# Four strip buffers of each sense and an XOR turn in a two-layer graph attention kernel

## The chip, the cores and the metric

The kernel runs on one core of one Trainium2 chip. The metric is the device time of one execution in microseconds (us), as the median of a few executions. Engines are named as the profile names them: PE is TensorE, with PEld its weight loads, DVE is VectorE, ACT is ScalarE, POOL is GpSimd, and SP is SyncE, which here only issues DMAs; SPq is its queue.

## The reference

Two layers of graph attention over N = 4096 nodes, width D = 512, H = 8 heads of F = 64. Both use one adjacency `adj` of 4096 x 4096 int32 (symmetric, some 0.4% ones). Each layer's result is added to its input and normalised by rows.

```python
def _L0_gnn_ref(h, adj, W, a):
    hp = jnp.einsum('nd,hdf->hnf', h, W)
    f_src = jnp.einsum('hnf,hf->hn', hp, a_src)
    f_dst = jnp.einsum('hnf,hf->hn', hp, a_dst)
    e = jax.nn.leaky_relu(f_src[:, :, None] + f_dst[:, None, :], ALPHA)
    e = jnp.where(adj[None] > 0, e, NEG_FILL)
    att = jax.nn.softmax(e, axis=-1)
    out = jnp.einsum('hij,hjf->hif', att, hp)
    ...
    return jax.nn.elu(out)

def _L1_gnn_ref(x1, x2, v, adj):
    ...
    scores = jnp.einsum('hnd,hmd->hnm', q, k)
    scores = jnp.where(adj > 0, scores, NEG_FILL)
    attn = jax.nn.softmax(scores, axis=-1)
    out = jnp.einsum('hnm,hmd->hnd', attn, vv)
    return out.transpose(1, 0, 2).reshape(n, -1)

x = _layernorm(x + _L0_gnn_ref(x, adj, L0_gnn_W, L0_gnn_a), axis=-1)
x = _layernorm(x + _L1_gnn_ref(x, L1_gnn_x2, L1_gnn_v, adj), axis=-1)
```

## The kernel before

A first block prepares weights, the source and destination terms of layer 0, and the mask of node block 0. The second block, which the change touches, is a row of 75 **slots**, T = 0 to 74. Nodes are cut into NB = 8 blocks of 512 queries. Slot T does one head of layer 0 (called gat) for block T // 8, head T % 8, while T < 64; and one head of layer 1 (att) ten slots later (LAG = 10), so att runs in slots 10 to 73. In every slot an inner counter k runs over 16 pairs of key tiles (256 keys each).

For a pair of gat, ACT makes `steps` (L1082, two activations), DVE ANDs them with the edges `adjT` into `mpos` (L1193) and XORs that with the edges into `mneg` (L1199), and PE gathers both against `uw` (L1020). `steps`, `mpos` and `mneg` have rings of four, so ACT may be about three pairs ahead of DVE and PE. For a pair of att, PE makes scores plus mask (L984, L1003, L1004, the mask from `nmT`), ACT the exponent `E` (L1093), DVE a low part `plo` (L1205), and PE weighs `vs` (L1038).

**Strips.** The edges of the next node block have to be turned, and while a block runs (slots 0 to 55) each slot makes two strips of it, n = 2T and 2T + 1, of 256 keys x 512 queries; 112 in all. A strip goes through six steps, each on its own engine queue:
- SP `load_adj(n)` (L665, DMA L669): 512 KB of int32 into `adj_s`;
- POOL `mask_half` (L777, L781): compares with 0 into the bf16 `adj_n`;
- PE `adj_half` (L947, L955): eight transposes into the one PSUM bank `psA`, at k = 2 (even strip) and k = 12 (odd strip), after the strip before has left the bank (`strip_made`);
- ACT `strip_copy` (L1110, L1115): `psA` times EDGE = 2.0 into the fp8 tile `strip`, at k = 5 and k = 15;
- DVE `strip_turned` (L1217, L1221): `strip_no` = 1 - strip / 2, at k = 7 and k = 15;
- SP `store_strip` (L671, DMAs L674 and L676): both tiles to DRAM, from where `load_adjT` and `load_nmT` read them a block later.

`adj_s`, `adj_n`, `strip` and `strip_no` have one buffer each. So POOL's mask of strip n waits until PE has turned strip n - 1 (`adjps_ready`), the load of n + 1 waits for the mask of n (`adjn_ready`), and ACT's copy of strip n waits until the DMA of strip n - 1 has landed in DRAM (`strip_out`).

**SP** issues in program order (L710 to L764). For each quarter c of a slot: key and value loads of att, then `load_uw` for the next head, which waits for the gather of pair 4c + 3; `load_kv`; `store_v` and `store_kT`; at c = 0 the load of strip 2T + 1; at c = 1 the store of strip 2T and the load of strip 2T + 2; at c = 3 the store of strip 2T + 1; after c = 3 `load_src`.

**POOL** runs `head` (L892): the sums of the head before (`gat_sums`, `gat_divide`), `kv_tile`, `gat_elu`, `kv_tile`, the mask of strip 2T + 1, `kv_tile`, shifts, the mask of strip 2T + 2, `kv_tile`. The four `kv_tile` per slot (L783, keys and values split in high and low halves) are there in slots 0 to 7 alone; in these slots ACT squares keys (L1125), DVE reduces and copies them (L1209, L1215), PE turns them (L1048). `gat_elu` waits for ACT's `elu_part` (L1105) at k = 6, right after the strip copy at k = 5; `gat_divide` for DVE's reciprocal at k = 3 (L1284). After slots 1 and 2 DVE makes the mask of block 0 (`not_allowed`, L1225). Slot 8 and 9 form the queries of the first att block (`x_plus_g`, `rstd_step`, `q_low`, `make_shift` on POOL).

Of the kernel before, what the change touches and what calls it, by code (L numbers as in the profile page):

```python
# [68 lines left out]
def bass_gat_then_masked_attention(  # L69
# [72 lines left out]
    with ExitStack() as whole:  # L142
# [351 lines left out]
        with ExitStack() as main:  # L494
            HALF = IB // 2
            HB = SUB * F1
            nmT = sb(main, "nmT", [P, NT, IB], F8)
            adj_s = sb(main, "adj_s", [P, SUB, HALF], I32)
            adj_n = sb(main, "adj_n", [P, SUB, HALF], BF16)
            strip = sb(main, "strip", [P, 2, IB], F8)  # L500
            strip_no = sb(main, "strip_no", [P, 2, IB], F8)
            uw = sb(main, "uw", [P, NT, 2 * UW], F16)
            kT = sb(main, "kT", [P, N], F16)
            vs = sb(main, "vs", [P, NT, 2 * F1], F16)
# [75 lines left out]
            adjT_in = named("adjT_in", 8)  # L580
            nmT_in = named("nmT_in", 8)
            nm0_made = sem(main, "nm0_made")
            adj_in = sem(main, "adj_in")
            adjn_ready = sem(main, "adjn_ready")
            adjps_ready = sem(main, "adjps_ready")
            strip_made = sem(main, "strip_made")
            strip_no_made = sem(main, "strip_no_made")
            strip_out = sem(main, "strip_out")
            strip_no_out = sem(main, "strip_no_out")
# [58 lines left out]
            with nc.Block() as block:  # L648

                @block.sync  # L650
                def _(sp):
# [13 lines left out]
                    def load_adj(n):  # L665

                        b, h = n // 2 // H + 1, n // 2 % H
                        at = h * IB + n % 2 * HALF
                        sp.dma_start(adj_s[:], adj_b[b, :, :, at : at + HALF]).then_inc(adj_in, 16)  # L669

                    def store_strip(n):  # L671
                        b, t = n // 2 // H + 1, n // 2 % H * 4 + n % 2 * 2
                        sp.wait_ge(strip_made, n + 1)
                        sp.dma_start(adjT_d[b, :, t : t + 2, :], strip[:]).then_inc(strip_out, 16)  # L674
                        sp.wait_ge(strip_no_made, n + 1)
                        sp.dma_start(nmT_d[b, :, t : t + 2, :], strip_no[:]).then_inc(strip_no_out, 16)  # L676

                    def load_adjT(s, c):
                        sp.wait_ge(strip_out, 16 * (2 * (s.gb * H + c) + 2))
                        sp.wait_ge(mneg_made, s.T * PAIRS + 2 * c + 2)  # L680
                        sp.dma_start(rows4(adjT, c), adjT_d[s.gb + 1, :, c * 4 : (c + 1) * 4, :]).then_inc(adjT_in[c], 16)

# [17 lines left out]
                        sp.dma_start(kT_d[:, :, j * 2 * P : (j + 1) * 2 * P].rearrange("h p n -> p h n"), kT_s[:, j % 2]).then_inc(kT_out[j % 2], 16)  # L700

                    load_adj(0)
                    load_src(0)
                    for c in range(4):
                        load_uw(0, c)
# [4 lines left out]
                    for T in range(SLOTS + 1):  # L710
                        s = slot(T)
                        turned = s.gat and s.gat_next and s.gh == H - 1
                        masked = s.att and s.ah == H - 1 and s.ab < NB - 1
                        if T == LAG - 1:
                            for i in range(2):
                                sp.wait_ge(kT_out[i], 16 * (NT // 4))
                                sp.wait_ge(vv_out[i], 16 * (NT // 4))
                        for c in range(4):
                            if s.att_next:
                                if masked:  # L720
                                    load_nmT(s, 2 * c)
# [24 lines left out]
                            if c == 0 and 2 * T + 1 < STRIPS:  # L746
                                sp.wait_ge(adjn_ready, 2 * T + 1)
                                load_adj(2 * T + 1)
                            if c == 1 and 2 * T < STRIPS:
                                store_strip(2 * T)  # L750
                            if c == 1 and 2 * T + 2 < STRIPS:
                                sp.wait_ge(adjn_ready, 2 * T + 2)
                                load_adj(2 * T + 2)
                            if c == 1 and s.att and s.ah == 1 and s.ab < NB - 1:
                                sp.wait_ge(xa_ready, s.ab + 1)
                                sp.wait_ge(q_lo, (s.ab + 1) * SUB)
                                sp.dma_start(X1[:], x_b[s.ab + 1]).then_inc(x_in2, 16)
# [8 lines left out]
                    sp.wait_ge(strip_out, 16 * STRIPS)  # L766
                    sp.wait_ge(strip_no_out, 16 * STRIPS)

                @block.gpsimd
                def _(pool):  # L770
# [5 lines left out]

                    def mask_half(T, half):  # L777
                        n = T * 2 + half
                        hold(adj_in, n * 16 + 16)
                        hold(adjps_ready, n)  # L780
                        nc.gpsimd.tensor_scalar(adj_n[:], adj_s[:], 0.0, None, ALU.is_gt).then_inc(adjn_ready, 1)  # L781

                    def kv_tile(t):  # L783

# [148 lines left out]

                    nc.gpsimd.memset(mhalf[:], -0.5).then_inc(consts, 1)
                    nc.gpsimd.memset(phalf[:], 0.5).then_inc(consts, 1)
                    nc.gpsimd.memset(vs[:], 0.0).then_inc(v_ones, 1)
                    hold(v_ones, 1)
                    nc.gpsimd.memset(vv[:, :, :, :, F : F + 1], 1.0).then_inc(v_ones, 1)
                    hold(consts, 2)
# [6 lines left out]
                def _(pe):  # L946
                    def adj_half(s, half):  # L947
# [4 lines left out]
                            pe.wait_ge(qT_ready, s.A + 2)  # L952
                        for t in range(2):
                            for r in range(SUB):
                                last = nc.tensor.transpose(psA[:, t, r, :], adj_n[:, r, t * P : (t + 1) * P], identb[:])  # L955
                        last.then_inc(adjps_ready, 1)

                    def q_step(s):
# [115 lines left out]
                def _(act):  # L1074
# [35 lines left out]
                    def strip_copy(s, half):  # L1110
                        n = s.T * 2 + half
                        act.wait_ge(adjps_ready, n + 1)
                        need(act, strip_no_made, n)
                        need(act, strip_out, n * 16)
                        act.activation(strip[:].rearrange("p t n -> p (t n)"), psA.rearrange("p t s n -> p (t s n)"), ACT.Copy, scale=EDGE, saturate=False).then_inc(strip_made, 1)  # L1115

                    def scaled(which, rows, r, ready):
                        act.activation(
# [60 lines left out]
                def _(dve):  # L1179
                    def words(t):  # L1180

                        return t.bitcast(I32)
# [33 lines left out]

                    def strip_turned(s, half):  # L1217
                        n = s.T * 2 + half
                        dve.wait_ge(strip_made, n + 1)
                        need(dve, strip_no_out, n * 16)  # L1220
                        nc.vector.tensor_scalar(  # L1221
                            strip_no[:].rearrange("p t n -> p (t n)"), strip[:].rearrange("p t n -> p (t n)"), -1.0 / EDGE, 1.0, ALU.mult, ALU.add, saturate=False
                        ).then_inc(strip_no_made, 1)

                    def not_allowed(part):  # L1225
# [108 lines left out]
```

## Time and profile before

| | us |
|---|---|
| median of 3 runs | 3649.92 (3644.22 to 3650.77) |
| the profiled execution | 3640.63 |
| its span, first to last instruction | 3638.8 |
| first block, up to the first DMA of the slots | 212.5 |
| slots 0 to 9, without att | 212.5 to about 603 |
| slots with gat and att (10 to 63) | about 603 to 3285 |
| last slots, att alone | 3285 to 3638.8 |
| PE busy | 3332.9 (92%) |
| ACT, DVE, POOL busy | 2797.6, 2589.4, 1376.7 |

A view by windows gives the busy time of each engine in stretches of the span; the waits say which engine stood idle, before which instruction, and what it was released by; the timeline lists instructions in order of time with the idle time before them in square brackets. The copy of the sums, `wallU` (L1098), comes at k = 1 of each slot from 1 on and marks the slots: it starts at 251.88, 288.98, 327.36, 370.15, 405.33, 442.23, 475.80, 512.20, 553.13 and 602.91 us for slots 1 to 10. "Slot" with a time means from one of these marks to the next.

### The profile page before, as it was taken

What the parts mean: (1) busy time and instruction counts of PE and PEld (TensorE: products, weight loads), DVE (VectorE), ACT (ScalarE), POOL (GpSimd) and SP (SyncE); (2) the same over time, 40 slices, a digit from 0 to 9 for tenths busy, and PEclk for the clock granted to TensorE, in tenths of its full rate; (3) what the DMA queues carried; (4) which work ended last, traced back from release to release, by engine and by line L of the source; (5) the groups of instructions that cost most, each with busy time, mean ns of one, the idle gap of its engine ahead of it and who ended that gap; (6) DMA issues with size and microseconds to landing.
All of it is one profiled execution on the core that took longest, in us unless ns stands there. A gap on an engine that the chain in (4) does not pass through costs nothing.

```text
span 3638.8 us, 148268 instructions
## 1 busy us (share of the span) xinstructions
PE 3332.9 (92%) x65921; PEld 2498.2 (69%) x65921; DVE 2589.4 (71%) x3698; ACT 2797.6 (77%) x3751; POOL 1376.7 (38%) x1110
## 2 busy tenths in 40 slices
PE   4956776999899999999899999999999999999998
PEld 3446665777677767777677767776777767776665
DVE  4558775777777777777677777777777777666665
ACT  3456667888888888888888888888888888886654
POOL 3557773333433334334333353334433332223100
PEclk9977778999999999999999999999999999999999
DMA  5477873445444444444454544444444434322221
GB/s 179 147 226 204 231 232 121 140 124 160 131 150 128 146 123 144 148 134 151 121 156 124 156 131 143 137 139 136 143 147 132 141 110 125 99 79 81 77 68 46
DMA packets 308703, 501.36 MB, mean 138 GB/s; under 512 B 27352, under 2 KB 162520, under 8 KB 308056
## 3 DMA queue, kind: packets, MB, share of 16 engines
q1 hardware_dynamic: 308064, 491.88, 44.8%
q8 instruction: 519, 8.50, 1.0%
q14 instruction: 120, 0.98, 0.1%
HBM read 419.95 MB, written 71.83 MB: 135 GB/s over the span
## 4 chain that ended last, share of the span: by engine, by line
PE 69%; issue 8%; ACT 6%; POOL 5%; DMA 3%; DVE 2%; SPq 1%; POOLq 0%; ACTq 0%; DVEq 0%
PE ps_all L1020 20%; PE ps_all L1038 18%; PE ps_all L1003 12%; PE ps_all L1004 10%; PE ps_all L984 6%; ACT steps L1082 3%; ACT E L1093 2%; PE ps_all L1002 2%; DMA adj_s<-in_adj_dram 1%; DMA adjT_scratch<-strip 1%; POOL qq L876 1%; PE ps_all L955 1%; ACT qq L1135 1%; PE ps_all L967 1%; DVE mneg L1199 1%
## 5 line engine op out<-in xcount | busy, mean ns | idle before, releaser
L1205 DVE TENSOR_TENSOR plo<-E 128x1024 f16<-128x1024 f32 x1024 | 1295.3, 1266 | 730.7 <-PE ps_all L1038 515.2
L1093 ACT ACTIVATE E<-ps_all,shift_h 128x1024 f32<-128x1024 f32 x1024 | 1139.4, 1113 | 484.7 <-PE ps_all L1004 436.1
L1082 ACT ACTIVATE steps<-src_bc,dst_up 128x512 fp8e4<-128x512 f32 x2048 | 1347.6, 712 | 17.8 <-DMA src_bc<-src_scratch 14.0
L1038 PE MATMUL ps_all<-vs,E 128*128 128x65 f16 x16384 | 897.8, 195 | 5.1 <-DVE plo L1205 4.1
L1020 PEld LDWEIGHTS ps_all<-uw,mpos 128*128 128x128 fp8e4 x16384 | 651.7, 100 | 338.4 <-issue 72.8
L1038 PE MATMUL ps_all<-vs,plo 128*128 128x65 f16 x8192 | 864.3, 192 | 0.9 <-issue 0.9
L1038 PEld LDWEIGHTS ps_all<-vs,E 128*128 128x128 bf16 x16384 | 811.7, 98 | 43.7 <-DVE plo L1205 5.2
L1020 PE MATMUL ps_all<-uw,mpos 128*128 128x65 f16 x16384 | 692.5, 196 | 119.6 <-DVE mpos L1193 108.7
L1003 PE MATMUL ps_all<-qT,kT 128*128 128x512 f16 x2048 | 786.4, 384 | 0.0
L1004 PE MATMUL ps_all<-nmT,maskI 128*128 128x512 fp8e4 x2048 | 782.3, 382 | 0.0
L1038 PEld LDWEIGHTS ps_all<-vs,plo 128*128 128x128 f16 x8192 | 767.5, 100 | 1.0 <-issue 1.0
L1020 PE MATMUL ps_all<-uw,mneg 128*128 128x65 f16 x16384 | 697.9, 197 | 28.1 <-DVE mneg L1199 25.3
L1193 DVE TENSOR_TENSOR mpos<-steps,adjT 128x256 int32<-128x256 int32 x1024 | 514.6, 503 | 172.0 <-ACT steps L1082 145.4
L781 POOL TENSOR_SCALAR adj_n<-adj_s 128x1024 bf16<-128x1024 int32 x112 | 366.2, 3270 | 707.8 <-PE ps_all L955 646.2
L1020 PEld LDWEIGHTS ps_all<-uw,mneg 128*128 128x128 fp8e4 x16384 | 593.8, 100 | 38.3 <-DVE mneg L1199 35.7
L1199 DVE TENSOR_TENSOR mneg<-adjT,mpos 128x256 int32<-128x256 int32 x1024 | 613.9, 600 | 5.5
L1003 PEld LDWEIGHTS ps_all<-qT,kT 128*128 128x128 f16 x2048 | 199.0, 97 | 310.9 <-issue 191.0
L984 PE MATMUL ps_all<-qT,kT 64*128 64x512 f16 x1732 | 266.7, 387 | 79.1 <-ACT E L1093 78.5
L1004 PEld LDWEIGHTS ps_all<-nmT,maskI 128*128 128x128 bf16 x2048 | 201.0, 98 | 141.3 <-issue 3.3
L818 POOL TENSOR_TENSOR num<-wallU,fac 128x260 f32<-128x260 f32 x128 | 132.9, 1057 | 336.9 <-ACT wallU L1098 327.2
L1115 ACT ACTIVATE strip<-ps_all 128x1024 fp8e4<-128x1024 bf16 x112 | 113.7, 1015 | 89.6 <-DMA adjT_scratch<-strip 84.8
L836 POOL TENSOR_SCALAR elu<-elu 128x256 f32<-128x256 f32 x64 | 77.5, 1211 | 270.3 <-ACT elu L1108 270.3
(113 smaller groups left out, 2170.4 us busy)
## 6 DMA issues: line engine op xcount, KB each, us to landing
uw<-uw_scratch SPq DMA_DIRECT2D x256, 520.0 KB, 4.0
vs<-v_scratch SPq DMA_DIRECT2D x256, 260.0 KB, 4.2
kT<-kT_scratch SPq DMA_DIRECT2D x256, 256.0 KB, 3.3
adj_s<-in_adj_dram SPq DMA_DIRECT2D x112, 512.0 KB, 5.1
uw_scratch<-uws SPq DMA_DIRECT2D x16, 1040.0 KB, 5.0
src_bc<-src_scratch SPq DMA_DIRECT2D x64, 256.0 KB, 4.2
adjT_scratch<-strip SPq DMA_DIRECT2D x112, 128.0 KB, 3.9
nmT_scratch<-strip_no SPq DMA_DIRECT2D x112, 128.0 KB, 3.6
```

The costliest lines, as they stand in the source:

```text
L781: nc.gpsimd.tensor_scalar(adj_n[:], adj_s[:], 0.0, None, ALU.is_gt).then_inc(adjn_ready, 1)
L818: nc.gpsimd.tensor_tensor(to[:], wallU[:, k], fac[:, k, :, h : h + 1].to_broadcast([P, SUB, F1]), ALU.mult).then_inc(num_chain, 1)
L984: nc.tensor.matmul(dst, kT[rows, jt * P : (jt + 1) * P], qT[rows, i, t, :], start=True, stop=False)
L1003: nc.tensor.matmul(dst, kT[:, jt * P : (jt + 1) * P], qT[:, i, 1 - t, :], start=False, stop=False)
L1004: last = nc.tensor.matmul(dst, maskI[:], nmT[:, jt, :], start=False, stop=True)
L1020: last = nc.tensor.matmul(psU[k][:, r, :], masks[:, p % RING, at], uw[:, 2 * p + t, col : col + F1], start=(p == 0 and t == 0 and r == 0 a ...
L1038: last = nc.tensor.matmul(psO[:, r, :], w, vs[:, jt, half * F1 : (half + 1) * F1], start=(jt == 0 and r == 0 and n == 0), stop=(jt == NT - ...
L1082: last = act.activation(steps[:, p % RING, t, :], src_bc[:, s.i, :], ACT.Relu, bias=dst_up[:, jt, s.gh : s.gh + 1], scale=STEP_UP, saturat ...
L1093: act.activation(E[:, g % RING, :], psS[g % 2], ACT.Exp, bias=shift_h[:, s.i : s.i + 1], scale=SCALE).then_inc(e_ready, 1)
L1193: nc.vector.tensor_tensor(words(mpos[:, p % RING, :]), words(steps[:, p % RING].rearrange("p t n -> p (t n)")), edges(p), ALU.bitwise_and) ...
L1199: nc.vector.tensor_tensor(words(mneg[:, p % RING, :]), edges(p), words(mpos[:, p % RING, :]), ALU.bitwise_xor).then_inc(mneg_made, 1)
L1205: nc.vector.tensor_tensor(plo[:, g % 2, :], E[:, g % RING, :], Ehi[:, g % RING, :], ALU.subtract).then_inc(plo_done, 1)
```

## The change

The single tiles become rings. `adj_s` and `adj_n` get two buffers each, `strip` and `strip_no` four (RING = 4), with a semaphore for each buffer of the DMAs. The mask of strip n waits for PE to have turned strip n - 2, ACT's copy of strip n for the DMA of strip n - 4, and strips are loaded one strip earlier: two before slot 0, and in each slot 2T + 2 and 2T + 3 at the places where 2T + 1 and 2T + 2 stood. DVE's turn is no longer 1 - strip / 2 in fp8 but an XOR of 256 words with a tile `every` that holds EDGE everywhere, so the complement has 2.0 where it had 1.0 (it is multiplied with -2^100, and any such score's exponent is zero). POOL fills `every` ahead of the slots. `load_adjT` waits for its two strips one after the other. `psA` remains one bank, and no engine's order of steps changes but for the loads.

```diff
@@
-            adj_s = sb(main, "adj_s", [P, SUB, HALF], I32)
-            adj_n = sb(main, "adj_n", [P, SUB, HALF], BF16)
-            strip = sb(main, "strip", [P, 2, IB], F8)
-            strip_no = sb(main, "strip_no", [P, 2, IB], F8)
+            adj_s = sb(main, "adj_s", [P, 2, SUB, HALF], I32)
+            adj_n = sb(main, "adj_n", [P, 2, SUB, HALF], BF16)
+            strip = sb(main, "strip", [P, RING, 2, IB], F8)
+            strip_no = sb(main, "strip_no", [P, RING, 2, IB], F8)
+            every = sb(main, "every", [P, 2 * IB], F8)
@@
                     def load_adjT(s, c):
-                        sp.wait_ge(strip_out, 16 * (2 * (s.gb * H + c) + 2))
+                        for n in (2 * (s.gb * H + c), 2 * (s.gb * H + c) + 1):
+                            sp.wait_ge(strip_out[n % RING], n // RING * 16 + 16)
@@
                     load_adj(0)
+                    load_adj(1)
                     load_src(0)
@@
-                            if c == 0 and 2 * T + 1 < STRIPS:
+                            if c == 0 and 2 * T + 2 < STRIPS:
                                 sp.wait_ge(adjn_ready, 2 * T + 1)
-                                load_adj(2 * T + 1)
+                                load_adj(2 * T + 2)
@@
-                            if c == 1 and 2 * T + 2 < STRIPS:
+                            if c == 1 and 2 * T + 3 < STRIPS:
                                 sp.wait_ge(adjn_ready, 2 * T + 2)
-                                load_adj(2 * T + 2)
+                                load_adj(2 * T + 3)
@@
                     def mask_half(T, half):
                         n = T * 2 + half
-                        hold(adj_in, n * 16 + 16)
-                        hold(adjps_ready, n)
-                        nc.gpsimd.tensor_scalar(adj_n[:], adj_s[:], 0.0, None, ALU.is_gt).then_inc(adjn_ready, 1)
+                        hold(adj_in[half], T * 16 + 16)
+                        hold(adjps_ready, n - 1)
+                        nc.gpsimd.tensor_scalar(adj_n[:, half], adj_s[:, half], 0.0, None, ALU.is_gt).then_inc(adjn_ready, 1)
@@
+                    nc.gpsimd.memset(every[:], EDGE).then_inc(consts, 1)
                     nc.gpsimd.memset(vs[:], 0.0).then_inc(v_ones, 1)
@@
                         act.wait_ge(adjps_ready, n + 1)
-                        need(act, strip_no_made, n)
-                        need(act, strip_out, n * 16)
+                        need(act, strip_no_made, n - RING + 1)
+                        need(act, strip_out[n % RING], n // RING * 16)
@@
                         dve.wait_ge(strip_made, n + 1)
-                        need(dve, strip_no_out, n * 16)
-                        nc.vector.tensor_scalar(
-                            strip_no[:].rearrange("p t n -> p (t n)"), strip[:].rearrange("p t n -> p (t n)"), -1.0 / EDGE, 1.0, ALU.mult, ALU.add, saturate=False
+                        need(dve, strip_no_out[n % RING], n // RING * 16)
+                        nc.vector.tensor_tensor(
+                            words(strip_no[:, n % RING].rearrange("p t n -> p (t n)")),
+                            words(strip[:, n % RING].rearrange("p t n -> p (t n)")), words(every[:]), ALU.bitwise_xor,
                         ).then_inc(strip_no_made, 1)
```

## Rows read from the trace of the kernel before

**Rows 1.** Windows: stretch, length, PE, PEld, DVE, ACT, POOL busy, clock, DMA share, GB/s

```profile
212.50:251.90 39.40, 22.66 (x544) 21.56 (x544) 24.66 (x42) 26.31 (x43) 22.25 (x19) 0.76 0.85 272
251.90:289.00 37.10, 27.49 (x560) 25.75 (x560) 27.88 (x43) 24.60 (x42) 27.83 (x28) 0.73 0.80 212
289.00:327.40 38.40, 24.85 (x560) 22.94 (x560) 34.53 (x46) 24.85 (x42) 29.64 (x26) 0.82 0.73 214
327.40:370.20 42.80, 26.21 (x560) 24.48 (x560) 33.77 (x46) 24.73 (x42) 30.85 (x26) 0.76 0.76 197
370.20:405.30 35.10, 27.08 (x560) 25.30 (x560) 27.36 (x43) 24.54 (x41) 26.68 (x26) 0.71 0.80 231
405.30:442.20 36.90, 26.56 (x560) 24.59 (x560) 29.75 (x46) 24.62 (x41) 27.27 (x26) 0.77 0.82 226
442.20:475.80 33.60, 25.67 (x560) 23.55 (x560) 28.09 (x42) 24.64 (x41) 26.37 (x26) 0.80 0.85 243
475.80:512.20 36.40, 26.33 (x560) 24.04 (x560) 29.73 (x46) 24.63 (x41) 27.67 (x26) 0.77 0.90 259
...
699.50:2891.00 2191.50, 2121.55 (x44543) 1607.20 (x44540) 1634.55 (x2385) 1851.54 (x2469) 824.00 (x642) 0.99 0.46 140
```

**Rows 2.** Waits of ACT, 212.5 to 553.1 us: total, times, longest

```profile
ACT strip L1115 <- DMA adjT_scratch<-strip: 84.8, 14, 12.4
...
ACT strip L1115 <- PE ps_all L955: 4.8, 2, 2.4
```

**Rows 3.** Waits of DVE, 251.9 to 512.2 us

```profile
DVE mpos L1193 <- ACT steps L1082: 33.6, 20, 5.0
DVE rdu L1284 <- POOL num L822: 10.2, 6, 2.5
```

**Rows 4.** Waits of POOL, 212.5 to 553.1 us

```profile
POOL adj_n L781 <- DMA adj_s<-in_adj_dram: 40.4, 10, 5.5
POOL elu L836 <- ACT elu L1108: 32.5, 8, 5.8
```

**Rows 5.** Waits, 605 to 2890 us, all engines

```profile
POOL adj_n L781 <- PE ps_all L955: 640.9, 40, 18.0
DVE plo L1205 <- PE ps_all L1038: 426.0, 518, 3.3
...
PE ps_all L1020 <- DVE mneg L1199: 13.4, 15, 1.7
```

**Rows 6.** Timeline of ACT, slots 0 and 6: start, duration, instruction, [idle before <- releaser]

```profile
248.51 1.02 ACT L1115 ACTIVATE strip<-ps_all 128x1024 fp8e4<-128x1024 bf16 x1 [3.42 <-DMA adjT_scratch<-strip]
...
454.23 1.02 ACT L1115 ACTIVATE strip<-ps_all 128x1024 fp8e4<-128x1024 bf16 x1 [5.99 <-DMA adjT_scratch<-strip]
...
472.43 1.02 ACT L1115 ACTIVATE strip<-ps_all 128x1024 fp8e4<-128x1024 bf16 x1 [2.39 <-PE ps_all L955]
```

**Rows 7.** Timeline of ACT, slot 8

```profile
522.70 1.02 ACT L1115 ACTIVATE strip<-ps_all 128x1024 fp8e4<-128x1024 bf16 x1 [5.01 <-DMA adjT_scratch<-strip]
```

**Rows 8.** Timeline at the first slot, SP's queue, POOL and ACT

```profile
212.51 0.37 SPq L669 DMA_DIRECT2D adj_s<-in_adj_dram  x1
...
212.59 3.56 POOL L936 MEMSET vs<- 128x4160 f16 x1
...
217.25 2.77 POOL L781 TENSOR_SCALAR adj_n<-adj_s 128x1024 bf16<-128x1024 int32 x1 [0.71 <-DMA adj_s<-in_adj_dram]
...
218.79 3.78 ACT L1082 ACTIVATE steps<-src_bc,dst_up 128x512 fp8e4<-128x512 f32 x6 [13.97 <-DMA src_bc<-src_scratch]
```

**Rows 9.** The turn L1221 by its line: duration in ns, min/median/max

```profile
L1221 DVE TENSOR_SCALAR strip_no<-strip x112: 677/685/1755, 236.3 to 2895.1; 128x1024 fp8e4<-128x1024 fp8e4 x112
```

**Rows 10.** Timeline of DVE and POOL, 361 to 364 us

```profile
361.17 1.15 POOL L796 TENSOR_TENSOR XA<-E,XA 128x512 f16<-128x512 f32 x1
361.28 1.32 DVE L1193 TENSOR_TENSOR mpos<-steps,adjT 128x256 int32<-128x256 int32 x1
...
363.82 0.41 DVE L1193 TENSOR_TENSOR mpos<-steps,adjT 128x256 int32<-128x256 int32 x1
```

More of the change, by code:

```diff
@@ L582, in bass_gat_then_masked_attention @@
             nm0_made = sem(main, "nm0_made")
-            adj_in = sem(main, "adj_in")
+            adj_in = named("adj_in", 2)
             adjn_ready = sem(main, "adjn_ready")
@@ L587, in bass_gat_then_masked_attention @@
             strip_no_made = sem(main, "strip_no_made")
-            strip_out = sem(main, "strip_out")
-            strip_no_out = sem(main, "strip_no_out")
+            strip_out = named("strip_out", RING)
+            strip_no_out = named("strip_no_out", RING)
             x_in2 = sem(main, "x_in2")
@@ L668, in load_adj @@
                         at = h * IB + n % 2 * HALF
-                        sp.dma_start(adj_s[:], adj_b[b, :, :, at : at + HALF]).then_inc(adj_in, 16)
+                        sp.dma_start(adj_s[:, n % 2], adj_b[b, :, :, at : at + HALF]).then_inc(adj_in[n % 2], 16)
                     def store_strip(n):
@@ L673, in store_strip @@
                         sp.wait_ge(strip_made, n + 1)
-                        sp.dma_start(adjT_d[b, :, t : t + 2, :], strip[:]).then_inc(strip_out, 16)
+                        sp.dma_start(adjT_d[b, :, t : t + 2, :], strip[:, n % RING]).then_inc(strip_out[n % RING], 16)
                         sp.wait_ge(strip_no_made, n + 1)
-                        sp.dma_start(nmT_d[b, :, t : t + 2, :], strip_no[:]).then_inc(strip_no_out, 16)
+                        sp.dma_start(nmT_d[b, :, t : t + 2, :], strip_no[:, n % RING]).then_inc(strip_no_out[n % RING], 16)
                     def load_adjT(s, c):
-                        sp.wait_ge(strip_out, 16 * (2 * (s.gb * H + c) + 2))
+                        for n in (2 * (s.gb * H + c), 2 * (s.gb * H + c) + 1):
+                            sp.wait_ge(strip_out[n % RING], n // RING * 16 + 16)
                         sp.wait_ge(mneg_made, s.T * PAIRS + 2 * c + 2)
@@ L765, in _ @@
                     sp.wait_ge(out_done, 16 * NB)
-                    sp.wait_ge(strip_out, 16 * STRIPS)
-                    sp.wait_ge(strip_no_out, 16 * STRIPS)
+                    for i in range(RING):
+                        sp.wait_ge(strip_out[i], 16 * (STRIPS // RING))
+                        sp.wait_ge(strip_no_out[i], 16 * (STRIPS // RING))
                 @block.gpsimd
@@ L938, in _ @@
                     nc.gpsimd.memset(vv[:, :, :, :, F : F + 1], 1.0).then_inc(v_ones, 1)
-                    hold(consts, 2)
+                    hold(consts, 3)
                     hold(v_ones, 2)
@@ L954, in adj_half @@
                             for r in range(SUB):
-                                last = nc.tensor.transpose(psA[:, t, r, :], adj_n[:, r, t * P : (t + 1) * P], identb[:])
+                                last = nc.tensor.transpose(psA[:, t, r, :], adj_n[:, half, r, t * P : (t + 1) * P], identb[:])
                         last.then_inc(adjps_ready, 1)
@@ L1112, in strip_copy @@
                         act.wait_ge(adjps_ready, n + 1)
-                        need(act, strip_no_made, n)
-                        need(act, strip_out, n * 16)
-                        act.activation(strip[:].rearrange("p t n -> p (t n)"), psA.rearrange("p t s n -> p (t s n)"), ACT.Copy, scale=EDGE, saturate=False).then_inc(strip_made, 1)
+                        need(act, strip_no_made, n - RING + 1)
+                        need(act, strip_out[n % RING], n // RING * 16)
+                        act.activation(strip[:, n % RING].rearrange("p t n -> p (t n)"), psA.rearrange("p t s n -> p (t s n)"), ACT.Copy, scale=EDGE, saturate=False).then_inc(strip_made, 1)
                     def scaled(which, rows, r, ready):
@@ L1218, in strip_turned @@
                         n = s.T * 2 + half
+                        if n == 0:
+                            dve.wait_ge(consts, 3)
                         dve.wait_ge(strip_made, n + 1)
-                        need(dve, strip_no_out, n * 16)
-                        nc.vector.tensor_scalar(
-                            strip_no[:].rearrange("p t n -> p (t n)"), strip[:].rearrange("p t n -> p (t n)"), -1.0 / EDGE, 1.0, ALU.mult, ALU.add, saturate=False
+                        need(dve, strip_no_out[n % RING], n // RING * 16)
+                        nc.vector.tensor_tensor(
+                            words(strip_no[:, n % RING].rearrange("p t n -> p (t n)")),
+                            words(strip[:, n % RING].rearrange("p t n -> p (t n)")), words(every[:]), ALU.bitwise_xor,
                         ).then_inc(strip_no_made, 1)
```

## The prediction

> **What bounds the kernel now.** I read the windows by slot first, to see where PE is not the bound. From slot 11 on PE is busy 2121.55 of 2191.5 us [rows 1], and strips cost nobody there: POOL stands 640.9 us before its mask, waiting for PE's transposes, but it has nothing else to do; PE's gather waits for DVE only 13.4 us, while DVE waits 426 us for PE [rows 5]. A strip that comes sooner buys nothing in that stage. Slots 0 to 7 are different: PE is busy 25 to 27 us of a slot of 33.6 to 42.8 us, ACT 24.6, DVE 27 to 35, POOL 26 to 31 [rows 1]. No engine is full, so a loop of waits sets the pace.
>
> The waits of ACT name it: 84.8 us in 14 times before `strip_copy`, each ended by the landing of the store of the strip before, and only 4.8 us there for PE [rows 2]. The waits of DVE show that this reaches the path: 33.6 us for ACT's `steps`, and 10.2 us for POOL's sums [rows 3]. The waits of POOL show the second wait on a single buffer: 40.4 us for the strip's load; and 32.5 us for ACT's `elu`, which stands right behind the strip copy [rows 4]. By the code the loop is closed through SP: the store of strip 2T + 1 is queued behind `store_v` and `store_kT`, thus behind POOL's last `kv_tile`; ACT's next copy waits for that store, POOL's `gat_elu` for ACT, and the next tiles for POOL.
>
> **The change, part by part.**
>
> *The rings of `strip` and `strip_no`.* ACT's wait for the store goes: the store of four strips back is two slots old. What is late next is PE: in slot 6 the odd strip already found its store landed and still waited 2.39 us for the transposes [rows 6], as ACT runs three pairs ahead of PE and k = 12 against 15 (k = 2 against 5 for the even one) is just that distance. I take 2.39 us as the new wait of every copy. In slots 1 to 7 ACT waits 84.8 + 4.8 less the two waits outside, 5.01 us in slot 8 [rows 7] and 3.42 us in slot 0 [rows 6], so 81.2 us; 14 copies x 2.39 us = 33.5 us stay; 47.7 us would go. These slots take 260.3 us together (the seven lengths of rows 1), so by ACT alone 212.6 us would be left.
>
> *The second `adj_s` and `adj_n`.* POOL's 40.4 us before the mask go, since the load is issued a strip earlier. POOL comes to `gat_sums` in time where it is now some 5 us late, which also takes DVE's 10.2 us for the sums.
>
> *What then binds.* Three floors for slots 1 to 7, each a sum over the seven rows of rows 1. DVE: busy 211.1 us. POOL: busy 196.3 us, and its waits for `elu`, of which I keep all, as it arrives earlier by about what ACT does: 32.5 us in eight slots, seven eighths of which are 28 us, so 224 us, and about 4 us of short waits inside its chain: 229 us. DMA: share times length is 210.0 us; but the share has not been over 0.90 in any of these slots, so 210 / 0.90 = 233 us. Slot by slot with the highest of the three (slots 2 and 3 held by DVE's `not_allowed` or by DMA, slot 7 already at share 0.90) it is 237 us. I take 232 us, so 28 us gained, with 211 us (49 gained) and DMA at its present mean share of 0.82, 256 us (4 gained), as bounds.
>
> *Slots 0, 8 and 9.* The odd strip of slot 0 waits 3.42 us [rows 6], of which 1.0 us goes. In slot 8 the copy's 5.01 us [rows 7] fall to 2.4: 2.6 us, and this counts in full, for behind it stand `elu`, `x_plus_g` and the chain on POOL that ends with the first shift in slot 9, for which ACT waits. Bounds 0 and 5 us.
>
> *The second load ahead of `load_src(0)`.* It is in front of the transfer for which ACT waits until 218.79 us [rows 8]. It costs at least its issue, 0.37 us [rows 8], and at most that and 512 KB at the 272 GB/s of this stretch [rows 1], 1.9 us. I take 1 us. The loads inside the slots keep their places in SP's queue and wait for the same count of masks as before; behind them stand `load_uw` and `load_kv`, released no later.
>
> *The fill of `every`.* A quarter of the elements of the 3.56 us memset [rows 8], so at most 0.9 us on POOL, ahead of the first mask, which waited 0.71 us for its load in any case and ends at 220.0 us [rows 8], while ACT starts the first pair at 218.79 and PE needs the mask two pairs later. Nothing. If that cover were gone it would cost 0.9 us once.
>
> *The XOR.* The turn takes 0.685 us in the median [rows 9]. The XOR has the form of `mpos`, two inputs of 256 words: 0.41 us when alone, 1.32 us when it meets a two-input instruction of POOL [rows 10]. So each turn is between 0.27 us cheaper and 0.64 us dearer. For the 20 strips of slots 0 to 9 this is -5 to +13 us on DVE, which has 18 us (229 less 211) to its floor's neighbour in slots 1 to 7; for the 92 later strips it lies behind DVE's wait for PE. Zero, in the sum.
>
> A rule of the Trainium skill speaks against this edit: "VectorE: DVE Perf Modes", section "Why `tensor_tensor` can't do 2×_2P or 4×", has an instruction with two tensors without the two-port modes that one with a single tensor can use. By element count alone, then, two inputs would cost more than one; the rows have it the other way round when POOL is quiet, 0.41 us against 0.685, since the XOR goes over words, a quarter of the elements. By the rule taken for the same elements a turn would take twice 0.685 us (an estimate from the page and rows 9), 14 us more on DVE for the first 20 strips, and the forecast would lose nothing up to the 18 us above and some us beyond it.
>
> *New waits.* The second semaphore of `load_adjT` is met when the first is, as both strips are stored in the same slot. DVE's wait for `every` is met before slot 0. Nothing stands behind either.
>
> Sum: 28 + 1.0 + 2.6 - 1 = 30.6, so **31 us** off the profiled execution: 3640.6 - 31 = 3610 us. The runs shown have their median at 3649.92, 9.3 us above the profiled one, and I forecast their like: 3649.9 - 31 = **3619 us**.
>
> **The rivals.**
>
> *Half eaten by DMA or POOL.* The key and value loads come later as the share rises, since SP holds them behind POOL's tiles, and POOL waits for them instead of the strips. For it: shares of 0.73 to 0.90 [rows 1], and slot 7, with the highest, is no faster than its neighbours. Against it: slot 6 had 0.85 and was the shortest. At a share of 0.85 the seven slots take 210 / 0.85 = 247 us: 13 gained, with the rest 16, so 3634 us.
>
> *The change does not do what it says.* The one `psA` holds the six steps together: PE turns strip n only after ACT's copy of n - 1, the rings are never more than one deep, and POOL's chain is the real pace, with its waits moved from strips to `elu` and tiles. For it: all of POOL's work is in order, and 196 us of it are busy. Against it: the 2.39 us of slot 6 is what remains with the store gone. It would leave 0 to 7 us: about 3647 us.
>
> *Slower: the XOR in the long stage.* If DVE meets POOL's two-input work at each of the 92 strips of slots 10 to 55 and PE has no slack behind it, each costs 0.64 us: 59 us, against 31 gained, so 28 us slower, 3678 us. It decides from half of these strips on. Against it: the 426 us for which DVE waits for PE there, and 13.4 us the other way [rows 5]. The Trainium skill has such meetings as a lock: "SBUF — State Buffer", section "Who interferes with whom", says that a DVE instruction with two SBUF inputs contends with a GpSimd one that reads SBUF and the later one is held to the end of the other. The rows agree (1.32 us against 0.41), and it is the ground of this rival.
>
> **How the numbers follow.** The forecast, 20 to 45 us gained, has 0.72; more than 45 us, by ACT's and DVE's floors, 0.03; half eaten, 8 to 20 us, 0.11; no effect 0.10; slower 0.04. A difference below 0.2% (7.3 us) can't be told from none. So faster 0.86, same 0.10, slower 0.04. The range leaves out the slower case, most of the case of no effect, and what lies beyond the floors: 3600 (50 gained, the floor of DVE in slots 1 to 7 and the rest) to 3641 us (9 gained, DMA at little over its present share).
>
> **What would show it.** ACT's waits for the stores gone from the list, and `strip_copy` waiting some 2.4 us for L955 instead; POOL's wait for `adj_s` gone; the slots 1 to 7 at 31 to 36 us by the marks of `wallU`, DMA shares near 0.9; slots 10 to 73 as long as before to a microsecond. `strip_no` in two kinds, near 0.41 and near 1.3 us. I am wrong if ACT's wait for PE is well over 2.4 us, if new waits for key and value loads appear on POOL or ACT, or if PE's wait for DVE from slot 11 on grows beyond 13.4 us.

## The result, and the profile after

The changed kernel takes 3587.23 us in the median (3582.42 to 3592.85) beside 3648.39 us of the kernel before in the same runs: ratio 0.983, 95% interval 0.982 to 0.985, 61 us less. The prediction was 3619 us, 31 us less, in a range from 3600 to 3641: the way was right, the size only half. Timed again later, the changed kernel had 3584.16 us and the kernel before 3633.07 us, ratio 0.986 (0.983 to 0.988), 49 us less. That is more than the 31 us forecast, too, but inside the gain of 9 to 50 us that the range stood for.

The profiled execution's span went from 3638.8 to 3580.6 us, 58.2 us. The marks of `wallU` say where (us, by trace; a slot is from its mark to the next):

| stretch | before | after | difference |
|---|---|---|---|
| up to the first DMA of the slots | 212.51 | 213.65 | +1.1 |
| from there to the mark of slot 1 | 39.37 | 41.73 | +2.4 |
| slots 1 to 7 | 260.3 | 215.5 | -44.8 |
| slot 8 | 40.9 | 36.9 | -4.1 |
| slot 9 | 49.8 | 50.3 | +0.5 |
| from the mark of slot 10 to the end | 3035.9 | 3022.5 | -13.4 |

The same windows by slot as in [rows 1], of the changed kernel, slots 1 to 4 and 7; slots 5 and 6 are as long as slot 4 (length, then busy of PE, PEld, DVE, ACT, POOL, granted clock, DMA share, GB/s):

```profile
255.40:283.30 27.90, 21.68 (x560) 20.12 (x560) 25.64 (x41) 24.71 (x40) 25.52 (x26) 0.94 1.03 276
283.30:318.00 34.70, 23.20 (x560) 22.06 (x560) 32.49 (x46) 25.08 (x40) 30.24 (x26) 0.80 0.84 253
318.00:352.50 34.50, 23.01 (x560) 21.89 (x560) 32.42 (x46) 24.99 (x41) 30.29 (x26) 0.85 0.89 231
352.50:381.90 29.40, 22.25 (x560) 20.50 (x560) 28.85 (x44) 24.85 (x41) 26.80 (x26) 0.94 0.93 274
...
440.70:470.90 30.20, 22.09 (x560) 20.30 (x560) 29.65 (x45) 24.90 (x41) 27.60 (x27) 0.94 1.07 294
```

Slot for slot, the third number behind the length, DVE, has come within 0.5 to 2.3 us of the length. POOL is further off, and the DMA share has gone past 1.0, so it is no share of a full pipe. The granted clock, 0.71 to 0.82 in [rows 1], is 0.80 to 0.94 here, and the same 3920 matmuls took 159.4 us of PE instead of 184.2. No term of the prediction was about that, but PE does not set the pace of these slots: DVE waits for it 2.7 us in all seven.

The waits of the changed kernel in these seven slots, longest first; of PE's own the longest that has a releaser:

```profile
PE ps_all L1025 <- DVE mpos L1198: 40.3, 26, 7.3
ACT strip L1120 <- PE ps_all L960: 25.2, 13, 3.8
POOL gb L832 <- DVE rdu L1292: 16.1, 7, 3.0
...
ACT plo L1130 <- DMA E<-in_L_gnn_x_dram: 7.4, 8, 1.9
...
DVE mpos L1198 <- ACT steps L1087: 2.7, 4, 0.9
...
POOL elu L840 <- ACT elu L1113: 1.9, 2, 1.1
```

ACT's wait for stores [rows 2] is gone and stands as a wait for PE's transposes. Its 7.4 us for key loads are new in these slots, which the prediction had named as a sign of being wrong; they cost little, since DVE waits for ACT's `steps` only 2.7 us. POOL's wait for the strip's load [rows 4] is gone, too. POOL's wait for `elu`, 32.5 us in [rows 4], is 1.9 us here; POOL now waits for DVE's reciprocal. DVE's waits, 33.6 and 10.2 us [rows 3], have shrunk to 2.7 us and two smaller ones. DVE is idle for 9.2 us of the 215.5, and PE and POOL wait for it.

From slot 10 on, the waits of [rows 5] look like this in the changed kernel (560 to 2845 us):

```profile
POOL num L822 <- ACT wallU L1103: 708.3, 36, 24.9
DVE plo L1210 <- PE ps_all L1043: 447.3, 499, 3.2
...
PE ps_all L1025 <- DVE mneg L1204: 10.7, 15, 1.4
```

POOL's idle time has only changed its name, from the mask to the next sums, and PE waits no more for DVE than before. The slots away from a block change take 47.77 us in both kernels, up to slot 55.

### The profile page after: what moved, and what is told of

Its sections match the earlier page's. It is cut to its first block, busy times and chain, and to the rows that moved or that the text cites. A ratio compares the mean times of both kernels' runs of the same rounds, so it can differ in the third digit from the quotient of the medians.

```text
span 3580.6 us, 148266 instructions
## 1 busy us (share of the span) xinstructions
PE 3297.5 (92%) x65921; PEld 2468.9 (69%) x65921; DVE 2553.8 (71%) x3698; ACT 2800.5 (78%) x3751; POOL 1359.0 (38%) x1111
## 4 chain that ended last, share of the span: by engine, by line
PE 72%; ACT 7%; issue 6%; DVE 6%; POOL 3%; DMA 0%; SPq 0%; POOLq 0%; DVEq 0%; ACTq 0%
PE ps_all L1025 21%; PE ps_all L1043 18%; PE ps_all L1008 12%; PE ps_all L1009 11%; PE ps_all L989 6%; ACT steps L1087 3%; DVE mpos L1198 2%; ACT E L1098 2%; PE ps_all L1007 2%; PE ps_all L960 1%; DVE mneg L1204 1%; ACT qq L1140 1%; PE ps_all L972 1%; POOL qq L880 1%; DVE stats L1240 1%
## 5 line engine op out<-in xcount | busy, mean ns | idle before, releaser
L1025 PEld LDWEIGHTS ps_all<-uw,mpos 128*128 128x128 fp8e4 x16384 | 639.9, 98 | 311.5 <-issue 60.2
L1025 PE MATMUL ps_all<-uw,mpos 128*128 128x65 f16 x16384 | 679.6, 195 | 95.8 <-DVE mpos L1198 89.5
L1025 PE MATMUL ps_all<-uw,mneg 128*128 128x65 f16 x16384 | 686.4, 196 | 28.0 <-DVE mneg L1204 25.3
L1198 DVE TENSOR_TENSOR mpos<-steps,adjT 128x256 int32<-128x256 int32 x1024 | 544.8, 532 | 143.9 <-ACT steps L1087 119.4
L1025 PEld LDWEIGHTS ps_all<-uw,mneg 128*128 128x128 fp8e4 x16384 | 583.1, 99 | 36.4 <-DVE mneg L1204 33.9
L1204 DVE TENSOR_TENSOR mneg<-adjT,mpos 128x256 int32<-128x256 int32 x1024 | 578.4, 565 | 5.5
L785 POOL TENSOR_SCALAR adj_n<-adj_s 128x1024 bf16<-128x1024 int32 x112 | 355.4, 3173 | 0.7 <-POOL vs L943 0.3
L832 POOL TENSOR_TENSOR gb<-num,rdu 128x256 f32<-128x256 f32 x64 | 39.3, 614 | 257.0 <-DVE rdo L1296 232.0
```

The costliest lines, as they stand in the source:

```text
L785: nc.gpsimd.tensor_scalar(adj_n[:, half], adj_s[:, half], 0.0, None, ALU.is_gt).then_inc(adjn_ready, 1)
L1025: last = nc.tensor.matmul(psU[k][:, r, :], masks[:, p % RING, at], uw[:, 2 * p + t, col : col + F1], start=(p == 0 and t == 0 and r == 0 a ...
L1198: nc.vector.tensor_tensor(words(mpos[:, p % RING, :]), words(steps[:, p % RING].rearrange("p t n -> p (t n)")), edges(p), ALU.bitwise_and) ...
L1204: nc.vector.tensor_tensor(words(mneg[:, p % RING, :]), edges(p), words(mpos[:, p % RING, :]), ALU.bitwise_xor).then_inc(mneg_made, 1)
```

## The experiments

All are measured by the same marks. "Rest" is from the mark of slot 10 to the end; "half clock" is the time that the trace's clock record has at 1.2 GHz, the lower of its two levels, in that rest after the first 25 us and before the fall that every run has in its last 12 to 15 us.

| kernel | slots 1 to 7 | DVE busy there | mark of slot 10 | rest | half clock |
|---|---|---|---|---|---|
| before | 260.3 | 211.1 | 602.9 | 3035.9 | 64.9 |
| before, once more (e12) | 258.2 | 210.5 | 601.1 | 3031.1 | 47.8 |
| XOR alone (e6) | 252.9 | 206.2 | 597.0 | 3033.2 | 61.4 |
| rings of strips alone, with XOR (e3) | 231.4 | 204.7 | 569.7 | 3029.2 | 54.6 |
| rings of adjacency alone, with XOR (e4) | 232.4 | 205.6 | 572.0 | 3028.5 | 47.8 |
| changed kernel | 215.5 | 206.3 | 558.1 | 3022.5 | 41.0 |
| changed, once more (e1) | 214.4 | 205.3 | 552.0 | 3032.9 | 61.4 |
| changed, a third time (e13) | 215.3 | 206.2 | 553.6 | 3030.5 | 58.0 |
| changed, old turn (e2) | 217.4 | 210.8 | 556.3 | 3032.7 | 54.6 |
| changed, turn made twice (e7) | 221.2 | 210.4 | 562.5 | 3035.2 | 44.4 |
| changed, more DMA (e11) | 216.7 | 205.6 | 558.2 | 3027.0 | 51.2 |
| changed, DVE relieved (e10) | 208.3 | 197.5 | 551.8 | 3033.8 | 61.4 |
| the same, once more (e14) | 209.3 | 200.3 | 543.7 | 3028.8 | 44.4 |

### The last 13 us: is it the rings? (e1, e12, e13)

The changed kernel unedited, e1:

> The changed kernel once more, as it stands. The trace after is 58 us shorter than before in two places: 45 us up to the mark of slot 10, and 13 us in the slots that follow a block change, where the time at half clock (granted 0.5) after slot 10 fell from about 65 to 41 us. Theory (clock): the 13 us are the granted clock, which falls after the stalls of a block change for a longer or shorter time, by where the stall happens to fall; then this run's slots 1 to 7 are 215.5 us again within 1 us, but the stretch from the mark of slot 10 to the end may lie anywhere from 3022 to 3036 us, and goes with its time at half clock. Rival (strips): the rings shorten those slots themselves; then the stretch is 3022 us again within 2 us.

The kernel before unedited, e12:

> The kernel before once more, as it stands. With the XOR alone slots 1 to 7 took 252.9 us and not 260.3. Theory (the XOR itself, 5 us less on DVE, gives these 7 us): 258 to 262 us again. Rival (slots paced by landings of stores vary from execution to execution by that much): anything from 250 to 262 us. Theory (clock): the stretch from slot 10 to the end goes with its time at half clock and may lie well below 3036 us, with no ring in the kernel.

The changed kernel unedited, e13:

> The changed kernel once more, timed beside the next one. Slots 1 to 7 214 to 216 us; the time 3580 to 3592 us.

Slots 1 to 7 repeat, as expected in all three to a tenth: 214.4 and 215.3 us with the rings, 258.2 without. The rest does not: 3032.9 and 3030.5 us with the same rings that once had 3022.5, and 3031.1 without rings that once had 3035.9. The ranges overlap. What goes with it is the clock, which the windows of one slot show, the slot after the first two of a block change (18, 34 or 50). First the kernel before, two slots of its profile:

```profile
1000.70:1050.90 50.20, 48.84 (x1000) 37.27 (x1001) 37.70 (x60) 43.47 (x59) 19.09 (x16) 0.97 0.42 133
2607.40:2658.70 51.30, 49.94 (x1000) 37.40 (x1001) 37.73 (x60) 43.56 (x59) 17.69 (x16) 0.94 0.40 125
```

The kernel before, second profile (e12):

```profile
2604.70:2653.40 48.70, 47.39 (x1001) 35.87 (x1002) 37.77 (x60) 43.46 (x60) 17.69 (x16) 1.00 0.44 136
```

The changed kernel:

```profile
955.60:1004.20 48.60, 47.23 (x1000) 35.80 (x1001) 37.12 (x60) 43.49 (x59) 17.48 (x16) 1.00 0.46 139
```

The changed kernel, second profile (e1):

```profile
949.80:1000.00 50.20, 48.82 (x1001) 37.07 (x1002) 37.13 (x60) 43.63 (x60) 17.55 (x17) 0.97 0.42 132
2549.40:2600.60 51.20, 49.83 (x1000) 37.34 (x1001) 37.10 (x60) 43.60 (x60) 17.36 (x16) 0.94 0.39 124
```

The same thousand matmuls take 47.2 to 47.4 us of PE at a granted clock of 1.00, 48.8 at 0.97 and 49.8 to 49.9 at 0.94, and the slot 48.6, 50.2 and 51.2 us, in either kernel. In the first profile of the changed kernel this slot took 48.6 us, as at the full clock, at three of the five block changes; in the first of the kernel before at none. All five together (slots 18, 26, 34, 42 and 50) take 253.8 us with 23.4 us of half clock in them there, and 246.6 us with 8.5 us here; in e12 it is 249.7 us with 13.6, in e1 251.7 with 19.5, in e13 249.9 with 15.8. So 7 us of the 58 between the two profiles are what these two executions had of half clock, not the rings. Why the clock falls in this slot in one execution and not in the other was not settled; before it stands a block change, in which PE idles 4 to 7 us in each of two slots.

Another 5 us lie in these two slots (16 and 17, 24 and 25, up to 48 and 49), and they are no chance of the execution. The windows of the five pairs, each from the mark of its first slot to the mark behind its second, in sum; kernel before, then changed kernel:

```profile
sum 557.83, PE 496.31 PEld 372.92 DVE 417.20 ACT 452.25 POOL 256.21; mean PE 99.26 PEld 74.58 DVE 83.44 ACT 90.45 POOL 51.24
sum 552.79, PE 495.49 PEld 372.05 DVE 406.64 ACT 452.48 POOL 246.32; mean PE 99.10 PEld 74.41 DVE 81.33 ACT 90.50 POOL 49.26
```

PE is idle for 61.5 us of the first and 57.3 us of the second sum. In e12 it is 63.0 us of 557.6, in e1 and e13 57.2 us of 552.2 and 554.2. So 4 to 6 us less of idle PE at the block changes belong to the change, and neither theory of e1 was quite right. Which part of the change does it was not tested by itself; the one profile of each that there is has 60.3 us of idle PE with the XOR alone (e6), 60.3 with both rings and the old turn (e2), and 57.3 with the rings of adjacency and the XOR (e4).

### Two loops, each enough to hold the slots (e3, e4, e6, e2)

```diff
 # e3: adj_s and adj_n with one buffer, as before
-            adj_s = sb(main, "adj_s", [P, 2, SUB, HALF], I32)
+            adj_s = sb(main, "adj_s", [P, SUB, HALF], I32)
-                        hold(adjps_ready, n - 1)
+                        hold(adjps_ready, n)
...
```

> Only the rings of strip and strip_no (with the XOR); adjacency with one buffer and loads as before. Theory (two loops, and both buffers are needed): ACT's 76 us of waits for stores go, POOL's 35 us for the strip's load stay or grow, as POOL's chain then binds: POOL busy 196 + 35 and some: slots 1 to 7 take 228 to 245 us, total some 15 to 30 us above the changed kernel. Rival (the store was the only loop): 216 to 220 us, total as the changed kernel.

```diff
 # e4: strip and strip_no with one buffer, as before
-            strip = sb(main, "strip", [P, RING, 2, IB], F8)
+            strip = sb(main, "strip", [P, 1, 2, IB], F8)
-                        need(act, strip_out[n % RING], n // RING * 16)
+                        need(act, strip_out[n % 1], n // 1 * 16)
...
```

> Only the second buffer of loaded and converted adjacency (with the XOR); one buffer of strip and strip_no. Theory (two loops): POOL's wait for the load goes, ACT's for the store stays near 5 us a copy: slots 1 to 7 take 240 to 256 us, and ACT waits 60 to 80 us for stores there. Rival (the load was the loop that mattered): 216 to 225 us.

Against 3641.41 us of the kernel before, these took 3603.91 (ratio 0.990, 0.988 to 0.992) and 3602.68 us (0.990, 0.988 to 0.991). Each ring alone, with the XOR, gains 28 to 29 us of the 260.3 in slots 1 to 7, both together 45. My theory was right for the first (231 in 228 to 245) and too pessimistic for the second: 232 us where 240 to 256 stood, and 40 us of waits for stores where 60 to 80 stood. The waits show why they don't add up. With the rings of strips alone, slots 1 to 7:

```profile
POOL adj_n L784 <- DMA adj_s<-in_adj_dram: 33.8, 14, 4.5
ACT plo L1129 <- DMA E<-in_L_gnn_x_dram: 31.5, 14, 4.5
DVE rdu L1291 <- POOL num L825: 16.6, 7, 3.6
```

With those of adjacency alone, slots 1 to 7:

```profile
ACT strip L1120 <- DMA adjT_scratch<-strip: 40.1, 10, 5.3
...
POOL elu L840 <- ACT elu L1113: 18.9, 7, 4.8
```

The first leaves POOL's wait for the load, 33.8 us of the 35 before; with its 193.7 us of busy time that is nearly the whole 231.4 us. With POOL late it also has 16.6 us of DVE's waits (10.2 before) and 31.5 us of ACT's, whose key loads SP holds behind POOL by its program. POOL's wait for ACT's `elu` is no longer among them. The second keeps 18.9 us of that, and ACT's wait for stores, but 40.1 us of it and not 76. The likely reason, not tested by itself, is that with POOL in time SP gets to the store sooner.

The XOR alone, on the kernel before (e6), and the old turn in the changed kernel (e2):

```diff
 # e2
-                        nc.vector.tensor_tensor(
-                            words(strip_no[:, n % RING].rearrange("p t n -> p (t n)")),
-                            words(strip[:, n % RING].rearrange("p t n -> p (t n)")), words(every[:]), ALU.bitwise_xor,
+                        nc.vector.tensor_scalar(
+                            strip_no[:, n % RING].rearrange("p t n -> p (t n)"), strip[:, n % RING].rearrange("p t n -> p (t n)"), -1.0 / EDGE, 1.0, ALU.mult, ALU.add, saturate=False
```

> The kernel before with the XOR turn alone; all four tiles with one buffer. Theory (loops of waits set the pace of slots 1 to 7, not DVE): these slots 258 to 262 us as before. Rival (the XOR frees POOL or DVE in these slots): 250 us or less. Theory (clock): the stretch from the mark of slot 10 to the end lies between 3022 and 3037 us and goes with its time at half clock, 3036 us at 65 us and 3022 at 41; if instead the rings shortened it, it is 3036 us as before whatever the clock.

> The changed kernel with the old turn, 1 - strip / 2 by one input, in place of the XOR. In slots 1 to 7 the XOR took 0.77 us in the mean where the old turn took 0.82. Theory (DVE is now the bound of slots 1 to 7, and the XOR hardly matters to it): 14 turns x 0.05 us, so these slots 215 to 218 us, and the whole within 5 us of the changed kernel. Rival (the XOR is part of the gain, as DVE gives POOL its port back sooner or later): the slots 1 to 7 take 220 to 228 us.

e6 had 252.9 us, 5 to 7 us below the two profiles of before, which differ by 2 us among themselves, and DVE was busy 4 to 5 us less: the 14 turns took 6.1 us there by XOR, 0.44 us each, and 11.4 us before. Neither expectation for these slots was met; from one profile I take a gain of the XOR there for probable, not shown. The rest, 3033.2 us at 61.4 us of half clock, lay where the clock theory had it. In the changed kernel the XOR is worth 2 to 3 us in these slots (217.4 in one profile against 214.4 to 215.5 in three), within what was expected. The whole took 3593.45 us against 3641.41 of before (0.987, 0.986 to 0.989); that is 6.7 us above the one run of e1 beside it, where at most 5 stood. The lines of DVE there, old turn:

```profile
L1228 DVE TENSOR_SCALAR strip_no<-strip 128x1024 fp8e4<-128x1024 fp8e4 x14 | 15.2, 1089 | 0.0
```

and XOR, in the changed kernel:

```profile
L1228 DVE TENSOR_TENSOR strip_no<-strip,every 128x256 int32<-128x256 int32 x14 | 10.8, 769 | 0.0
```

With POOL busy for nine tenths of the time, 196.6 of 217.4 us, the old turn is no longer 0.82 us, as the 14 of slots 1 to 7 were before, but 1.09 us in the mean. The XOR, too, has gone from 0.44 us in e6 to 0.77.

### What binds now: DVE or DMA? (e7, e11, e10, e14)

Every turn made a second time, into tiles nobody reads (e7):

```diff
+                        need(dve, spare_made, n - RING + 1)
+                        nc.vector.tensor_tensor(
+                            words(spare[:, n % RING]), words(strip[:, n % RING].rearrange("p t n -> p (t n)")), words(every[:]), ALU.bitwise_xor
+                        ).then_inc(spare_made, 1)
                         nc.vector.tensor_tensor(
                             words(strip_no[:, n % RING].rearrange("p t n -> p (t n)")),
```

> The changed kernel with every turn made twice on DVE, the first into a spare ring that nobody reads; 14 more instructions of 0.77 us in slots 1 to 7, 10.8 us. Theory (DVE binds these slots now): 215 becomes 223 to 227 us. Rivals (DMA, whose share is over 1.0 there, or POOL's chain binds): 215 to 218 us.

One more DMA of 512 KB for each of the first 16 strips (e11):

```diff
+                        if n < 16:
+                            sp.dma_start(more_d[n], adj_b[b, :, :, at : at + HALF]).then_inc(more_out, 16)
```

> The changed kernel with one more DMA of 512 KB beside each of the first 16 loads of adjacency, from the same rows into a spare place in DRAM; nobody waits for it before the end. It is 1.05 MB more a slot on about 8.2 MB. Theory (DVE binds): slots 1 to 7 stay within 215 to 220 us, SP's added issues included. Rival (DMA binds, at the 285 GB/s of these slots): 3.7 us more a slot, 241 us.

More DVE work lengthens slots 1 to 7 to 221.2 us, by 6 to 7; it was 8 to 12 that I expected, but DVE's busy time rose only by 4 us: the 14 instructions took 10.6 us, and the mean of `mpos` fell from 746 to 718 ns, that of `mneg` from 696 to 647. More DMA does next to nothing: 216.7 us, within the 215 to 220 of the theory and 1 to 2 us above the changed kernel, at 300 GB/s over the seven slots where that had 270. A bound by DMA would have shown as 241 us.

```profile
257.00:473.60 216.60, 156.28 (x3920) 146.64 (x3920) 205.56 (x305) 174.10 (x280) 191.73 (x176) 0.91 1.00 300
```

So DVE binds and DMA does not. The other way round, with DVE relieved (e10, and e14 the same kernel timed):

```diff
 # ACT makes the turned strip in slots 0 to 7, DVE none there
+                        if s.kv:
+                            need(act, strip_no_out[n % RING], n // RING * 16)
...
+                            act.activation(
+                                strip_no[:, n % RING].rearrange("p t n -> p (t n)"), psA.rearrange("p t s n -> p (t s n)"), ACT.Relu, bias=twos[:], scale=-EDGE, saturate=False
+                            ).then_inc(strip_no_made, 1)
...
 # block 0's mask
-                        nc.vector.tensor_scalar(
+                        nc.vector.tensor_tensor(
...
+                            words(every[:]).unsqueeze(1).to_broadcast([P, 4, IB // 2]), ALU.bitwise_xor,
...
 # order of the first loads
+                    load_src(0)
                     load_adj(0)
-                    load_adj(1)
-                    load_src(0)
...
+                    load_adj(1)
```

> The changed kernel with DVE relieved in slots 0 to 7: ACT makes the turned strip itself from the transposes (14 more instructions of about 1.0 us in slots 1 to 7), the mask of block 0 (four times 2.9 us on DVE in slots 2 and 3) is made by XOR over words, and the first source row is loaded ahead of the first adjacency. DVE loses 14 x 0.77 + 4 x about 1.5 = 17 us in slots 1 to 7. Theory (DVE binds): these slots 200 to 208 us, and ACT's first step 6.3 us after the first DMA of the slots, not 7 to 8. Rivals: DMA binds: 212 to 216 us; ACT becomes the bound through its two copies a strip: 215 to 225 us.

> The kernel with the turn on ACT in slots 0 to 7, block 0's mask by XOR and the source row first, timed. Slots 1 to 7 fell to 208 us from 215, and slot 0 is about 1.5 us shorter from the first DMA on. Theory (DVE's share of these slots is on the path): 6 to 10 us below the changed kernel in the median. Rival (the clock after block changes covers it): within 4 us.

Slots 1 to 7 fall to 208.3 and 209.3 us, just above the 200 to 208 of the theory and well below either rival, with DVE busy 197.5 and 200.3, 5 to 9 us less and not 17. ACT's first step comes 4.3 and 4.6 us after the first DMA of the slots, not 6.3. Timed beside the changed kernel, e14 has 3578.68 us in the median against 3584.16, 5.5 us less (to the kernel before 0.985, 0.982 to 0.987, against 0.986, 0.983 to 0.988). Marks and rest together say that these slots gain 5 to 7 us; the intervals of the whole overlap, so that it beats the changed kernel is likely, not shown. The forecast of 6 to 10 us was just missed.

## Why the prediction was wrong

- **Where the gain is, and which waits go.** Right. The wait for stores and that for the load went; ACT waits 25.2 us in 13 times, 1.9 us each, for PE where 2.39 us was taken; the slots away from a block change have not moved. ACT's 212.6 us, worked out from its waits, and DVE's 211 us of busy time each lie within 5 us of the 215.5 measured.
- **What then binds: this step failed.** It took the highest of three floors, 232 us for slots 1 to 7, so 28 us gained; 44.8 us were. Two of the floors were none. These 17 us are most of the miss; with them alone the time would have stayed inside the range, and the 13 us from slot 10 on carried it out.
  - *POOL, 229 us.* It was made of busy time and 28 us of waits for `elu`, kept because POOL "arrives earlier by about what ACT does". The wait is 1.9 us. ACT's `elu` stands behind the strip copy, and it was that copy's wait for the store which POOL was waiting out: with the rings of strips alone the wait for `elu` is gone (e3), with those of adjacency alone 18.9 us of it stay (e4). A wait that the change takes from ACT can't stand in POOL's floor. POOL's own floor was its 196 us of busy time.
  - *DMA, 233 us.* It divided by a share of 0.90, the highest seen. That was what these slots asked for, no limit: the share was 0.84 to 1.07 afterwards, and e11 moved 300 GB/s in 1 to 2 us more. The lower bound of the gain has a slip besides: the mean share of [rows 1] is 210.0 / 260.3 = 0.81 and not 0.82, with which nothing would be gained where 4 us stood. The Trainium skill could have warned: "DMA: Bandwidth & Descriptors", section "Specifications", has some 358 GB/s for one core's share of HBM, more than a third above the 259 GB/s of slot 7, whose share was 0.90 [rows 1]. No run here came to that figure.
  - What was given as the bound, DVE at 211 us, was the answer. DVE's busy time was 206 us, 5 us less by the XOR, and e7, e10 and e14 move the slots the way of DVE's work.
- **Slots 0, 8, 9 and the first loads.** Slot 8 gained 4.1 us against 2.6, in the bounds. In slot 0 the second load costs 0.8 to 2.1 us before ACT's first step (7.1 to 8.3 us after the first DMA in three profiles, against 6.2 to 6.3; 1 was taken, 1.9 the bound). The 1.0 us that slot 0 was to gain did not show: from the first DMA to the mark of slot 1 it is 39.4 and 39.9 us before, 40.2, 40.2 and 41.7 after.
- **The XOR at zero.** Wrong as soon as DVE binds: it is worth 2 to 3 us (e2), on the side of a gain. The rule of the Trainium skill, "VectorE: DVE Perf Modes", section "Why `tensor_tensor` can't do 2×_2P or 4×", taken for the same elements, would have made it dearer. A turn by words took 0.42 us in the median of all 112 and 0.77 in the mean of slots 1 to 7; the old turn took 0.69 in the median before and 1.09 in the mean of these slots in e2. The Trainium skill, "SBUF — State Buffer", section "Who interferes with whom", has one-input instructions in a two-port mode contend with GpSimd as well. The old turn's 1.09 us with POOL busy fits, if it runs in such a mode, which no run shows.
- **A term that was missing.** The rest's 13 us, where the prediction had slots 10 to 73 as long as before. It read one share of PE for the whole stage; of the 70 us without PE in that row, 61.5 us lie in ten slots at the block changes. There the change gains 4 to 6 us of PE's idle time. Some 7 us more go with the clock in the slots behind, and that part is luck, which a single profile of before could not show: two executions of one kernel differ by 2 to 10 us in the rest. By the marks that repeat, some 50 us are the change's own (an estimate: 43 to 46 in slots 1 to 7, 3 to 4 in slot 8, 4 to 6 at the block changes, less up to 2 in slot 0), near the 49 us of the second timing.
- **The rivals.** "Half eaten" and "does not do what it says" are both refuted by the slots; "slower by the XOR" by PE's 10.7 us of waits for DVE after slot 10. That more work on DVE can cost PE something shows at the block changes: with a second XOR a strip (e7) the rest took 3035.2 us at 44.4 us of half clock, 6 us more than e14 had at the same, and PE was idle in those ten slots for 64.1 us where the changed kernel had 57.3.

## What to carry to other kernels

When a buffer's wait is taken away, sum each engine's busy time over the stretch, without any wait that is itself released by what goes: the largest of these sums is the floor, and here the slots came to within 5% of it. Do so for the few slots at a block change by themselves, too, and not for a long stage as a whole. The rates a stretch had while it was waiting, a DMA share among them, are demands and no capacities. Where two single buffers close two loops through the same queue, take either away and a good half of the gain is there. Here the waits for stores shrank from 76 to 40 us when the single buffer of the loads went; the waits for loads stayed at 34 of 35 us when that of the stores did.

## What the runs showed that was not expected

The DMA share of a slot reached 1.07, and 300 GB/s went through with the seven slots 1 to 2 us longer, where repeats of one kernel differ by 1 to 2 us, too. A slot of a thousand matmuls, the same in either kernel, took 48.6, 50.2 or 51.2 us, by a granted clock of 1.00, 0.97 or 0.94, and from slot 10 on executions of one kernel differ by up to 10 us. A sum over slots with marks, in which three profiles of the changed kernel differ by 1 us, told a change of 6 us (e14) where whole times did not. The ten slots at the block changes, in which PE's idle time repeats to 0.1 us in the changed kernel, gained 4 to 6 us by a change that was made for another stage.
